# Loading part of a symmetric adjacency matrix and turning 272 blocks of it on chip, with the last four rows summed bank by bank

## The chip, the cores and the metric

The kernel runs on one core of a Trainium2 chip. The metric is the device time of one execution in microseconds (us). The kernel before took 1120.23 us, the median of three runs from 1119.61 to 1123.01 us.

## The reference

Four graph layers, each with a residual and a layer norm, act on x (4096 x 64) with the adjacency matrix adj (4096 x 4096, zeros and ones). The change lies in the first layer:

```
# adj is symmetric by construction, with ones on its diagonal
_a = jnp.logical_or(_a, jnp.swapaxes(_a, -1, -2))
# layer 0
deg = adj.sum(axis=0) + 1.0
dinv = jnp.where(deg > 0, jax.lax.rsqrt(deg), 0.0)
xw = x @ W
z = dinv[:, None] * xw
out = relu(dinv[:, None] * (adj.T @ z + z) + b)
x = layernorm(x + out)
# then: a graph attention layer with 8 heads on the same adjacency, a polynomial of adj of degree 3,
# and a last layer with adj @ x, each followed by layernorm(x + layer(x))
```

## The kernel before, in words

The adjacency is loaded from HBM once, as float32, and kept in SBUF as one byte per element (`adj8`, 32 rows of 128 x 4096; a row here is 128 node rows of the matrix). All later layers read it from there.

**The load stage (layer 0).** A row comes as two halves of 128 x 2048 float32, 1 MB each. Six buffers (`stage`) hold three rows. SyncE issues the 64 loads in order (L383 to L387). Each waits until the buffer's last half has been cast. ScalarE casts the left half of every row to fp8 and sums it for the degree, VectorE the right half (`cast_half`, L502 and L933). VectorE then adds the two partial degrees (`degree`, L939), ScalarE takes the root (`root_of_degree`, L508), VectorE the reciprocal (`inverse_root`, L944). GpSimd makes z of that row: dinv times the row's x @ W, split in three bfloat16 parts (L453 to L458), and the self loop's term with the bias (L461, L462). TensorE waits for z of row j, adds the self loop of row j-1 (`add_loop`, L735), and multiplies the 32 blocks of row j with the three parts of z: 96 products of 128 x 128 by 64 columns (L741 to L754). They sum into four PSUM banks, eight blocks of 64 columns each. In the last row a bank is reported as soon as its eight blocks are done (`bank_summed`).

Ahead of this TensorE transposes x in four groups and multiplies it with the first weights (L715 to L732), through banks 4 to 7. VectorE copies these products out while it casts the first four rows (L968). The weight sums for the attention layer (`score_weights`, L948) stand after row 8 in VectorE's queue. GpSimd keeps two sets of z parts, so it may be two rows ahead of TensorE (`rows_free`).

**Behind the load stage.** ScalarE and VectorE empty the four banks and do the layer norm, bank by bank (`evacuate`, `add_input`, `centre`, `square_sums`, `scale_x1`). TensorE runs ten filler products (`keep_busy`, L763), transposes the result and multiplies it with the second weights (`features`, L768). Score rows go through HBM. Then the mask stage begins on ScalarE (L614), which with what follows takes the rest of the span.

Every engine works through its own queue in the order in which the code stands; semaphores order the queues among each other. There is no planner.

Of the kernel before, what the change touches and what calls it, by code (L numbers as in the profile page):

```python
# [22 lines left out]
P = 128  # L23
# [16 lines left out]
def on_dve(k):  # L40

    part, whole = DVE_SHARE
    return (k + 1) * part // whole > k * part // whole

# [29 lines left out]
def graph_layers(nc, x, adj, w0, b0, w1, att_self, att_neigh, bias1, w2, out, sc_rows, sc_x):  # L74
# [18 lines left out]
    with ExitStack() as ctx:  # L93
# [11 lines left out]
        deg2 = sb("deg2", [P, 2, T])  # L105
# [40 lines left out]
        z_res = aux[:, T * F:T * F + 2 * F].rearrange("p (a f) -> p a f", f=F)  # L146
        z_part = aux[:, T * F + 2 * F:T * F + 5 * F].bitcast(BF16).rearrange("p (u q f) -> p u q f", u=2, q=3)
# [30 lines left out]
        deg_ready = sem("deg_ready")  # L178
        stage_read_act = sem("stage_read_act")
# [74 lines left out]


# [123 lines left out]
        def _(sp):  # L379
# [59 lines left out]
        def _(pool):  # L439
# [3 lines left out]
                                    base=0, pattern=[[-1, P]], channel_multiplier=1).then_inc(const_ready, 1)  # L443

            pool.wait_ge(w_loaded, 16 * 6)
            for j in range(T):
                u, t = j % 2, slice(j, j + 1)
                d = dinv[:, t].unsqueeze(2).to_broadcast([P, 1, F])
# [5 lines left out]
                chain.do(nc.gpsimd.tensor_copy(z_part[:, u, 0:1, :], xw[:, t, :]))  # L454
                chain.do(nc.gpsimd.tensor_tensor(z_res[:, 0:1, :], xw[:, t, :], z_part[:, u, 0:1, :], ALU.subtract))
                chain.do(nc.gpsimd.tensor_copy(z_part[:, u, 1:2, :], z_res[:, 0:1, :]))
                chain.do(nc.gpsimd.tensor_tensor(z_res[:, 1:2, :], z_res[:, 0:1, :], z_part[:, u, 1:2, :], ALU.subtract))
                nc.gpsimd.tensor_copy(z_part[:, u, 2:3, :], z_res[:, 1:2, :]).then_inc(z_ready, 1)  # L458

                r = root[:, t].unsqueeze(2).to_broadcast([P, 1, F])  # L460
                chain.do(nc.gpsimd.tensor_tensor(z_res[:, 0:1, :], b0_b[:, :].unsqueeze(1), r, ALU.mult))  # L461
                nc.gpsimd.tensor_tensor(xw[:, t, :], xw[:, t, :], z_res[:, 0:1, :], ALU.add).then_inc(loop_ready, 1)  # L462
# [19 lines left out]
        def _(act):  # L482
# [19 lines left out]
            def cast_half(j):  # L502

                act.wait_ge(stage_loaded[2 * j % STAGES], 16 * (2 * j // STAGES + 1))
                nc.scalar.activation(adj8[:, j, 0:NH], stage[2 * j % STAGES], ACT.Copy, scale=ONE_FP8, accum_out=deg2[:, 0, j:j + 1])\  # L505
                    .then_inc(stage_read_act, 1)
# [5 lines left out]
            copy_transposed(x_tr, 0, 1)  # L512
            copy_transposed(x_tr, 1, 2)
            cast_half(0)
            copy_transposed(x_tr, 2, 3)
            copy_transposed(x_tr, 3, 4)
            root_of_degree(0)
            for j in range(1, T):
                if j == T - 4:
                    act.wait_ge(prod_done, GROUPS)  # L520
                cast_half(j)
                root_of_degree(j)
# [177 lines left out]
        def _(pe):  # L700
# [40 lines left out]
            for j in range(T):  # L741
# [3 lines left out]
                for it in range(T):  # L745
                    for q in range(3):
                        last = nc.tensor.matmul(bank[it // 8][:, (it % 8) * F:(it % 8 + 1) * F],  # L747
                                                adj8[:, j, it * P:(it + 1) * P].bitcast(FP8), z_part[:, j % 2, q, :],
                                                start=(j == 0 and it % 8 == 0 and q == 0), stop=(j == T - 1), skip_group_check=True)
                    if j == T - 1 and it % 8 == 7 and it < T - 1:  # L750
                        last.then_inc(bank_summed, 1)
                if j == T - 1:
                    last = add_loop(j)
                last.then_inc(rows_free, 1)  # L754

# [167 lines left out]
        def _(dve):  # L923
# [9 lines left out]
            def cast_half(j):  # L933
                h = 2 * j + 1
                dve.wait_ge(stage_loaded[h % STAGES], 16 * (h // STAGES + 1))
                v.tensor_scalar(adj8[:, j, NH:2 * NH], stage[h % STAGES], ONE_FP8, 0.0, ALU.mult, ALU.add,  # L936
                                accum_out=deg2[:, 1, j:j + 1]).then_inc(stage_read_dve, 1)

            def degree(j):  # L939
                dve.wait_ge(stage_read_act, j + 1)  # L940
                dve.wait_ge(stage_read_dve, j + 1)
                v.tensor_tensor(deg[:, j:j + 1], deg2[:, 0, j:j + 1], deg2[:, 1, j:j + 1], ALU.add).then_inc(deg_ready, 1)  # L942
# [19 lines left out]
            for j in range(T):  # L962
                if j == T - 4:
                    dve.wait_ge(prod_done, GROUPS)
                cast_half(j)
                if j < GROUPS:
                    dve.wait_ge(prod_done, j + 1)
                    v.tensor_copy(xw[:, 8 * j:8 * j + 8, :].rearrange("p a f -> p (a f)"), bank[6 + j % 2][:, :]).then_inc(prod_copied, 1)  # L968
                degree(j)
                inverse_root(j)  # L970
                if j == 8:
# [379 lines left out]
```

## Time and profile before

| | |
|---|---|
| median of three runs | 1120.23 us |
| the profiled execution's own time | 1119.85 us |
| its span | 1118.1 us |
| mean granted TensorE clock | 0.879 |
| TensorE / weight loads / VectorE / ScalarE / GpSimd busy | 838.7 / 763.0 / 943.4 / 906.5 / 88.2 us |
| adjacency loads | 64 of 1 MB each, 12.7 us from issue to landing |
| bytes read from HBM | 85.79 MB |
| load stage | from the start to about 185 us |
| first mask of the attention layer | at 211 us |

The profile is one execution on the chip. Times count from the start of the span. PE is TensorE, PEld its weight loads, DVE VectorE, ACT ScalarE, POOL GpSimd, SP SyncE. In a row of instructions stand the start, the duration, the engine, the line of the kernel, the operation, the tile that it writes and those that it reads, the shapes and the count; in brackets stand the engine's idle time before it and what ended it.

### The profile page before, as it was taken

The numbers are of one execution on the slowest core, as the hardware profiler recorded it, in microseconds if no ns is written. First come the engines' busy times: TensorE is split into PE (matmuls) and PEld (weight loads), VectorE is DVE, ScalarE is ACT, GpSimd is POOL, SyncE is SP. The second block draws the span as 40 slices with busy tenths as digits, with TensorE's granted clock in tenths as the row PEclk, the third lists the DMA queues.
The fourth block names the chain that finished last, engine by engine and source line by source line (L and its number), as shares of the span: only waits on it lengthen the run. The fifth ranks groups of instructions, "written<-read, shape, count | busy, mean of one in ns | idle before, by whom it ended". The sixth has DMA issues, their size and how long they took to land.

```text
span 1118.1 us, 37721 instructions
## 1 busy us (share of the span) xinstructions
PE 838.7 (75%) x16966; PEld 763.0 (68%) x16966; DVE 943.4 (84%) x1050; ACT 906.5 (81%) x514; POOL 88.2 (8%) x270
## 2 busy tenths in 40 slices
PE   4877776566766666775767755767569999999996
PEld 4777775466766666775767755667558888887885
DVE  3564556799999999999999999999977776779898
ACT  3444434799999999999999998999958787887885
POOL 1443432000000000000000004010000000000000
PEclk7988988789798797888888877988879999999999
DMA  9999991400202002001010020010000000000001
GB/s 329 416 415 417 416 417 52 174 3 3 77 3 78 4 4 77 3 3 79 3 77 3 4 79 3 3 45 3 2 1 1 1 1 1 1 1 1 1 6 33
DMA packets 21745, 90.50 MB, mean 81 GB/s; under 512 B 11217, under 2 KB 11473, under 8 KB 12369
## 3 DMA queue, kind: packets, MB, share of 16 engines
q1 hardware_dynamic: 20688, 87.82, 19.8%
q8 instruction: 142, 2.33, 0.9%
q10 hardware_dynamic: 896, 0.20, 0.1%
q14 instruction: 19, 0.15, 0.0%
HBM read 85.79 MB, written 2.23 MB: 79 GB/s over the span
## 4 chain that ended last, share of the span: by engine, by line
DVE 30%; PE 25%; ACT 16%; issue 14%; DMA 13%; SPq 1%; DVEq 0%; ACTq 0%; POOL 0%; POOLq 0%
PE bank L863 17%; DMA big<-in_adj_dram 13%; ACT big L614 10%; DVE big L1086 9%; DVE big L1095 7%; ACT low L614 5%; PE bank L826 3%; DVE ring L1190 2%; DVE adj L936 2%; PE bank L877 2%; DVE low L1065 1%; DVE low L1086 1%; PE bank L874 1%; PE bank L834 1%; DVE low L1074 1%
## 5 line engine op out<-in xcount | busy, mean ns | idle before, releaser
L614 ACT ACTIVATE big<-big,low 128x4096 fp8e4<-128x4096 f32 x108 | 394.6, 3696 | 13.8 <-PE bank L826 11.6
L826 PE MATMUL bank<-low,big 128*128 128x54 bf16 x6656 | 243.7, 197 | 143.7 <-DVE big L1086 133.7
L826 PEld LDWEIGHTS bank<-low,big 128*128 128x128 fp8e4 x6656 | 222.7, 103 | 154.2 <-issue 153.2
L1086 DVE TENSOR_TENSOR big<-big,adj 128x1024 int32<-128x1024 int32 x208 | 254.1, 1245 | 6.7 <-ACT big L614 4.0
L863 PE MATMUL bank<-ring,rhs 128*128 128x512 f32 x1024 | 247.2, 396 | 4.9 <-DVE ring L1190 2.4
L637 ACT ACTIVATE ring<-adj 128x2048 fp32r<-128x2048 fp8e4 x114 | 212.9, 1910 | 34.1 <-PE bank L863 33.9
L1095 DVE TENSOR_SCALAR big<-big,low 128x4096 uint8<-128x4096 f32 x100 | 234.5, 2345 | 1.3 <-DVE low L1112 0.7
L863 PEld LDWEIGHTS bank<-ring,rhs 128*128 128x128 f32 x1024 | 189.3, 189 | 48.3 <-DVE ring L1190 6.5
L1190 DVE CAST ring<-adj 128x2048 fp32r<-128x2048 fp8e4 x142 | 171.2, 1223 | 37.5 <-PE bank L863 36.9
L614 ACT ACTIVATE low<-big,low 128x4096 fp8e4<-128x4096 f32 x48 | 177.3, 3693 | 0.0
L834 PE MATMUL bank<-low,adj 128*128 128x54 bf16 x4096 | 173.7, 198 | 2.8 <-issue 2.3
L834 PEld LDWEIGHTS bank<-low,adj 128*128 128x128 fp8e4 x4096 | 147.6, 103 | 4.1 <-issue 4.0
L936 DVE TENSOR_SCALAR_CACHE_REDUCE adj<-big 128x2048 uint8<-128x2048 f32 x32 | 73.1, 2286 | 76.9 <-DMA big<-in_adj_dram 76.7
L747 PE MATMUL bank<-low,adj 128*128 128x64 bf16 x3072 | 111.3, 203 | 5.5 <-issue 5.3
L747 PEld LDWEIGHTS bank<-low,adj 128*128 128x128 fp8e4 x3072 | 110.5, 106 | 6.2 <-issue 6.1
L826 PE MATMUL bank<-low 128*128 128x54 bf16 x1536 | 53.4, 193 | 45.9 <-DVE low L1086 44.8
L510 ACT ACTIVATE root<-deg 128x1 f32<-128x1 f32 x32 | 6.5, 203 | 94.1 <-DVE deg L942 94.1
L826 PEld LDWEIGHTS bank<-low 128*128 128x128 fp8e4 x1536 | 48.6, 101 | 49.3 <-issue 48.8
L505 ACT ACTIVATE adj<-big 128x2048 uint8<-128x2048 f32 x32 | 60.6, 1895 | 6.6 <-DMA big<-in_adj_dram 6.6
L1086 DVE TENSOR_TENSOR low<-low,adj 128x1024 int32<-128x1024 int32 x48 | 58.7, 1223 | 1.6
L738 PE MATMUL bank<-low,ident 128*128 128x64 f32 x64 | 14.4, 307 | 35.1 <-POOL low L458 35.1
L468 POOL MEMSET low<- 128x512 f32 x1 | 0.5, 524 | 452.7 <-DVE low L1118 452.7
(140 smaller groups left out, 547.2 us busy)
## 6 DMA issues: line engine op xcount, KB each, us to landing
big<-in_adj_dram SPq DMA_DIRECT2D x64, 1024.0 KB, 12.7
big<-scratch_rows SPq DMA_DIRECT2D x7, 2048.0 KB, 8.3
big<-scratch_rows SPq DMA_DIRECT2D x3, 512.0 KB, 3.9
feat<-in_x_dram SPq DMA_DIRECT2D x2, 512.0 KB, 5.7
scratch_x<-big SPq DMA_DIRECT2D x4, 256.0 KB, 2.8
big<-scratch_x SPq DMA_DIRECT2D x1, 1024.0 KB, 5.8
out_dram<-feat SPq DMA_DIRECT2D x8, 128.0 KB, 2.0
low<-in_L_gnn_weight_dram SPq DMA_DIRECT2D x8, 16.0 KB, 2.5
```

The source lines that it names most:

```text
L505: nc.scalar.activation(adj8[:, j, 0:NH], stage[2 * j % STAGES], ACT.Copy, scale=ONE_FP8, accum_out=deg2[:, 0, j:j + 1])\
L614: nc.scalar.activation(mask[k % RING].bitcast(FP8), s_row[e], ACT.Sigmoid, bias=k_cur[:, k:k + 1], scale=STEP, saturate=False).then_inc(cm ...
L637: nc.scalar.activation(slot(n), slot_source(n), ACT.Copy).then_inc(conv_act, 1)
L747: last = nc.tensor.matmul(bank[it // 8][:, (it % 8) * F:(it % 8 + 1) * F], adj8[:, j, it * P:(it + 1) * P].bitcast(FP8), z_part[:, j % 2, ...
L826: last = nc.tensor.matmul(bank[SUM_BANKS[e][it // PER_BANK]][:, c0:c0 + C3], m8[:, it * P:(it + 1) * P], g[:, jt, e, :, :].rearrange("p q ...
L834: last = nc.tensor.matmul(bank[4 + t // 2 % 2][:, t % 2 * C3:(t % 2 + 1) * C3].rearrange("p (m c) -> p m c", c=D + 1), adj8[:, j, t * P:(t ...
L863: last = nc.tensor.matmul(bank[c][:, :], rhs[:, j, :, :].rearrange("p e f -> p (e f)"), slot(n)[:, a, 512 * b:512 * (b + 1)], start=(j == ...
L877: last = nc.tensor.matmul(bank[c][:, k * P + a * F:k * P + (a + 1) * F], moved[:, m % 2, (2 * k + a) * P:(2 * k + a + 1) * P], fold[:, 0 i ...
L936: v.tensor_scalar(adj8[:, j, NH:2 * NH], stage[h % STAGES], ONE_FP8, 0.0, ALU.mult, ALU.add, accum_out=deg2[:, 1, j:j + 1]).then_inc(stage ...
L1086: v.tensor_tensor(m32, m32, a32, ALU.bitwise_and).then_inc(mask_ready, 1)
L1095: v.tensor_scalar(mask[k % RING].bitcast(U8), s_row[e], n_cur[:, k:k + 1], ONE_FP8, ALU.is_gt, ALU.mult)\
L1190: v.tensor_copy(slot(n), slot_source(n)).then_inc(conv_dve, 1)
```

## The change

The adjacency is symmetric, so the block (i, j) is the transpose of the block (j, i). The kernel after loads rows 0 to 3 whole, rows 4 to 11 from column 512 on, and rows 12 to 31 from column 1536 on: 752 of 1024 blocks. The other 272 are turned on chip. A turn (i, q) makes the four blocks 4q to 4q+3 of row i out of the four rows 4q to 4q+3: TensorE multiplies each with an identity in bfloat16 (`turner`) into one of the banks 4 to 7, and ScalarE (even turns) or VectorE (odd turns) brings the 512 columns to `adj8` with the sum for the degree. There are 68 turns. `plan_turns` gives each step (row of TensorE's loop) its turns; with these constants they are four in each of the steps 2 to 18 and none in the others. In a step they stand behind the blocks 3, 7, 11 and 15 of TensorE's row.

The order of the casts is written by steps: in step s ScalarE and VectorE cast row s+1 (`LEAD` 1, up to step 10) or row s+2 (from step 11, which casts two), and then empty the turns of step s. The weight sums and the first two product copies move ahead of VectorE's first cast; all four copies of transposed x move ahead of ScalarE's. The degree is a sum over two to five partial sums. GpSimd has eight sets of z parts instead of two, and takes rows 22 to 31 in pairs. The last four rows are summed bank by bank: bank 0 of rows 28 to 31, then bank 1 of them, and so on, with the last five self loops ahead of the last bank.

```diff
+LEAD = [1] * 11 + [2] * 21
+TURNS_OF_STEP = 4
+WIDTHS = (0, 4), (4, 8), (12, 20)
+def first_block(j):
+    return max(first for first, rows in WIDTHS if j >= first)
+def plan_turns(t, quad):
+    known_at = [next(s for s in range(t) if s + LEAD[s] >= i) for i in range(t)]
+    pending, plan = [], []
+    for s in range(t):
+        loaded = s + LEAD[s]
+        before = s - 1 + LEAD[s - 1] if s else -1
+        for q in range(t // quad - 1):
+            if before < quad * q + quad - 1 <= loaded:
+                pending += [(i, q) for i in range(quad * q + quad, t) if first_block(i) > quad * q]
+        pending.sort()
+        due = sum(known_at[i] <= s + 1 for i, q in pending)
+        n = max(due, TURNS_OF_STEP)
+        plan.append(pending[:n])
+        pending = pending[n:]
+    return plan
...
+        def half_of_row(j, c):
+            w = (N - first_block(j) * P) // 2
+            return slice(N - (2 - c) * w, N - (1 - c) * w)
+        def rows_known(s):
+            return range(0 if s == 0 else s + LEAD[s - 1], min(T, s + LEAD[s] + 1))
...
-                sp.dma_start(stage[h % STAGES], adj_t[j][:, c * NH:(c + 1) * NH]).then_inc(stage_loaded[h % STAGES], 16)
+                cols_of = half_of_row(j, c)
+                sp.dma_start(stage[h % STAGES][:, 0:cols_of.stop - cols_of.start], adj_t[j][:, cols_of]).then_inc(stage_loaded[h % STAGES], 16)
...
-            for j in range(T):
+            for j, n in [(j, 1) for j in range(SINGLE)] + [(j, 2) for j in range(SINGLE, T, 2)]:
...
-                pool.wait_ge(rows_free, j + 3)
-                pool.wait_ge(dinv_ready, j + 1)
+                if j + n > 8:
+                    pool.wait_ge(rows_free, j + n - 4)
+                pool.wait_ge(dinv_ready, j + n)
...
+            def leave_turned(n):
+                i, q = TURNS[n]
+                act.wait_ge(turned, n + 1)
+                nc.scalar.activation(adj8[:, i, QW * q:QW * (q + 1)], bank[4 + n % 4][:, :], ACT.Copy,
+                                     scale=ONE_FP8, accum_out=deg_part[:, i, 2 + q:3 + q]).then_inc(turn_left_act, 1)
...
+            for s in range(T):
+                for j in rows_known(s):
...
+                    cast_half(j)
+                    root_of_degree(j)
+                for n in range(TURNS_BY_STEP[s], TURNS_BY_STEP[s + 1]):
+                    if n % 2 == 0:
+                        leave_turned(n)
...
+            def turn(n):
+                i, q = TURNS[n]
...
+                pe.wait_ge(stage_read_act, QUAD * (q + 1))
+                pe.wait_ge(stage_read_dve, QUAD * (q + 1))
+                if n >= 4:
+                    pe.wait_ge(turn_left_dve if n % 2 else turn_left_act, (n - 4) // 2 + 1)
+                for r in range(QUAD):
+                    last = nc.tensor.matmul(bank[4 + n % 4][:, r * P:(r + 1) * P], adj8[:, QUAD * q + r, i * P:(i + 1) * P].bitcast(FP8), turner,
+                                            start=True, stop=True)
+                last.then_inc(turned, 1)
...
+            for j in range(T - LAST_ROWS):
                 pe.wait_ge(z_ready, j + 1)
                 if j >= 1:
                     add_loop(j - 1)
                 for it in range(T):
...
+                    last = row_block(j, it)
+                    here = len(TURN_PLAN[j])
+                    for n in range(min(here, it * here // HALF), min(here, (it + 1) * here // HALF)):
+                        turn(TURNS_BY_STEP[j] + n)
                 last.then_inc(rows_free, 1)
+            for b in range(GROUPS):
+                if b == GROUPS - 1:
+                    for j in range(T - LAST_ROWS - 1, T):
+                        add_loop(j)
+                for j in range(T - LAST_ROWS, T):
+                    if b == 0:
+                        pe.wait_ge(z_ready, j + 1)
+                    for it in range(8 * b, 8 * b + 8):
+                        last = row_block(j, it)
+                if b < GROUPS - 1:
+                    last.then_inc(bank_summed, 1)
+                else:
+                    last.then_inc(rows_free, LAST_ROWS)
...
+                turns = turns_of_row(j)
+                if turns >= 1:
+                    dve.wait_ge(turn_left_act, (turns + 1) // 2)
+                if turns >= 2:
+                    dve.wait_ge(turn_left_dve, turns // 2)
+                v.tensor_reduce(deg[:, j:j + 1], deg_part[:, j, 0:2 + first_block(j) // QUAD], AX_X, ALU.add).then_inc(deg_ready, 1)
...
+            score_weights()
+            copy_product(0)
+            copy_product(1)
+            for s in range(T):
+                for j in rows_known(s):
...
+                    cast_half(j)
+                    if j == 0:
+                        copy_product(2)
+                    degree(j)
+                    inverse_root(j)
+                    if j == 0:
+                        copy_product(3)
+                for n in range(TURNS_BY_STEP[s], TURNS_BY_STEP[s + 1]):
+                    if n % 2 == 1:
+                        leave_turned(n)
```

## Rows read from the trace of the kernel before

**Rows 1.** The span in 40 slices: granted TensorE clock in tenths, GB/s moved.
```profile
PEclk7988988789798797888888877988879999999999
...
GB/s 329 416 415 417 416 417 52 174 3 3 77 3 78 4 4 77 3 3 79 3 77 3 4 79 3 3 45 3 2 1 1 1 1 1 1 1 1 1 6 33
```

**Rows 2.** The chain of waits in the load stage: start, us, what.
```profile
20.56 2.31 DVE adj L936 x2
22.88 12.76 DMA big<-in_adj_dram
...
174.83 2.31 DVE adj L936 x2
```

**Rows 3.** Groups by line: busy us, mean ns, idle before and its releaser.
```profile
L936 DVE TENSOR_SCALAR_CACHE_REDUCE adj<-big 128x2048 uint8<-128x2048 f32 x32 | 73.1, 2286 | 76.9 <-DMA big<-in_adj_dram 76.7
```

**Rows 4.** TensorE in 5 us windows: window, length, busy (count), clock, DMA share, GB/s.
```profile
95.00:100.00 5.00, 5.00 (x98) 0.51 1.01 421
```

**Rows 5.** Timeline of one row through the engines, and the next row's products.
```profile
98.47 2.29 DVE L936 TENSOR_SCALAR_CACHE_REDUCE adj<-big 128x2048 uint8<-128x2048 f32 x1 [1.98 <-DMA big<-in_adj_dram]
...
100.86 0.16 DVE L942 TENSOR_TENSOR deg<-deg 128x1 f32<-128x1 f32 x1
...
101.29 0.16 DVE L946 RECIPROCAL dinv<-root 128x1 f32<-128x1 f32 x1 [0.27 <-ACT root L510]
101.63 0.29 POOL L453 TENSOR_TENSOR low<-low,dinv 128x64 f32<-128x64 f32 x1 [1.78 <-DVE dinv L946]
...
104.16 0.43 PE L738 MATMUL bank<-low,ident 128*128 128x64 f32 x2 [1.04 <-POOL low L458]
104.32 2.95 PEld L747 LDWEIGHTS bank<-low,adj 128*128 128x128 fp8e4 x96
...
104.53 0.32 POOL L462 TENSOR_TENSOR low<-low 128x64 f32<-128x64 f32 x1 [0.18 <-POOL low L461]
...
109.29 4.50 PEld L747 LDWEIGHTS bank<-low,adj 128*128 128x128 fp8e4 x96
```

**Rows 6.** Timeline: issue of the last small weight, a product copy, the weight sums' first and last.
```profile
5.41 0.45 ACTq L493 DMA_DIRECT2D low<-in_L_gnn_att_neigh_dram  x1
...
17.77 0.69 DVE L968 COPY low<-bank 128x512 f32<-128x512 f32 x1
...
59.93 0.20 DVE L955 TENSOR_TENSOR low<-low 64x64 f32<-64x64 f32 x1
...
62.13 0.29 DVE L959 COPY low<-low 128x256 f32<-128x256 f32 x1
```

**Rows 7.** DMA issues by line: count, KB each, median us from issue to landing.
```profile
big<-scratch_x SPq DMA_DIRECT2D x1, 1024.0 KB, 5.8
...
low<-in_L_gnn_att_neigh_dram ACTq DMA_DIRECT2D x1, 32.0 KB, 9.4
```

**Rows 8.** Timeline from TensorE's last product of layer 0 to the first mask.
```profile
185.05 0.48 PE L738 MATMUL bank<-low,ident 128*128 128x64 f32 x2
185.37 2.32 PE L766 MATMUL bank<-adj 128*128 128x512 fp8e4 x10
190.24 0.66 PE L710 MATMUL bank<-ident,big 128*128 128x128 f32 x4 [2.56 <-DVE big L1004]
...
200.39 2.44 PE L773 MATMUL bank<-low,big 128*128 128x160 f32 x16 [0.25 <-ACT big L500]
...
211.03 10.91 ACT L614 ACTIVATE big<-big,low 128x4096 fp8e4<-128x4096 f32 x3 [0.35 <-ACT low L601]
```

**Rows 9.** Timeline of TensorE's weight loads in the mask stage, 54 columns each.
```profile
226.91 0.88 PEld L826 LDWEIGHTS bank<-low 128*128 128x128 fp8e4 x32 [2.12 <-issue]
...
227.72 0.51 PEld L834 LDWEIGHTS bank<-low,adj 128*128 128x128 fp8e4 x16
...
228.16 0.88 PEld L826 LDWEIGHTS bank<-low,big 128*128 128x128 fp8e4 x32
```

**Rows 10.** Groups on GpSimd by line and form: a product of 1536 elements.
```profile
L375 POOL TENSOR_TENSOR feat<-feat,low 128x1536 f32<-128x1536 f32 x1 | 4.8, 4815 | 25.3 <-DVE low L1174 25.3
```

More of the change, by code:

```diff
@@ L252, in graph_layers, with turns_of_row @@
         block = ctx.enter_context(nc.Block())
+        QUAD, SINGLE, LAST_ROWS = 4, 22, 4
+        QW = QUAD * P
+        TURN_PLAN = plan_turns(T, QUAD)
+        TURNS = [turn for turns in TURN_PLAN for turn in turns]
+        TURNS_BY_STEP = [sum(len(turns) for turns in TURN_PLAN[:s]) for s in range(T + 1)]
+        def half_of_row(j, c):
+            w = (N - first_block(j) * P) // 2
+            return slice(N - (2 - c) * w, N - (1 - c) * w)
+        def turns_of_row(j):
+            return max((n + 1 for n, (i, q) in enumerate(TURNS) if i == j), default=0)
+        def rows_known(s):
+            return range(0 if s == 0 else s + LEAD[s - 1], min(T, s + LEAD[s] + 1))
         SUM_BANKS = (2, 3, 0, 1), (6, 7, 0, 1)
@@ L456, in _ @@
[L456 to L462, printed above, removed]
+                chain.do(nc.gpsimd.tensor_copy(part[:, :, 0, :], xw[:, t, :]))
@@ L739, in add_loop, with row_block @@
                                         start=False, stop=(j == T - 1), skip_group_check=True)
-            for j in range(T):
+            def turn(n):
+                i, q = TURNS[n]
+                if n == 0:
+                    pe.wait_ge(turner_ready, 1)
+                    pe.wait_ge(tr_copied, GROUPS)
+                    pe.wait_ge(prod_copied, GROUPS)
+                pe.wait_ge(stage_read_act, QUAD * (q + 1))
[6 more added lines that the diff above has]
+                last.then_inc(turned, 1)
+            def row_block(j, it):
+                for q in range(3):
+                    last = nc.tensor.matmul(bank[it // 8][:, (it % 8) * F:(it % 8 + 1) * F],
+                                            adj8[:, j, it * P:(it + 1) * P].bitcast(FP8), z_part[:, j % 8, q, :],
+                                            start=(j == 0 and it % 8 == 0 and q == 0), stop=(j == T - 1), skip_group_check=True)
+                return last
+            for j in range(T - LAST_ROWS):
                 pe.wait_ge(z_ready, j + 1)
@@ L960, in score_weights, with copy_product @@
                 dve.sem_inc(w1_ready, 1)
[L962 to L971, printed above, removed]
-                    score_weights()
+            def copy_product(m):
+                dve.wait_ge(prod_done, m + 1)
+                v.tensor_copy(xw[:, 8 * m:8 * m + 8, :].rearrange("p a f -> p (a f)"), bank[6 + m % 2][:, :]).then_inc(prod_copied, 1)
+            score_weights()
[3 more added lines that the diff above has]
+                for j in rows_known(s):
+                    if j == T - 4:
+                        dve.wait_ge(prod_done, GROUPS)
+                    cast_half(j)
[3 more added lines that the diff above has]
+                    inverse_root(j)
+                    if j == 0:
+                        copy_product(3)
+                for n in range(TURNS_BY_STEP[s], TURNS_BY_STEP[s + 1]):
+                    if n % 2 == 1:
+                        leave_turned(n)
             dve.wait_ge(dinv_ready, T)
```

65 lines of the change are left out of this document (36 added, 29 removed).

## The prediction

> **What bounds the kernel now.** I read the 40 slices first. The core moves 415 to 417 GB/s in slices 2 to 6 of 28 us each and almost nothing later [rows 1]. So the change can act on the load stage only, the first fifth of the span. The chain of waits says who sets the pace there: it alternates a load of 12 to 14 us (eleven of them after the first) with a cast on VectorE, from row 1's at 20.56 to row 31's at 174.83 [rows 2]. The groups agree: VectorE's 32 casts took 73.1 us, and before them it idled 76.7 us for the transfer [rows 3]. So a row takes (174.83 - 20.56)/30 = 5.14 us for 2.097 MB, 408 GB/s. TensorE is next in line: a row's 96 products take 2.95 us at the full clock and 0.27 us for the self loop ahead of them, 3.23 us in all, 63% of the row's time [rows 5].
>
> **The transfer.** Of 1024 blocks of 64 KB, 272 go. Rows 4 to 11 become 28 blocks (1.835 MB, 4.5 us at 408 GB/s), rows 12 to 31 become 20 blocks (1.311 MB, 3.2 us). After row 1 there are 688 blocks left, so the last row would land at 20.56 + 688 x 65,536 B / 408 GB/s = 131.1 us instead of 174.8. That alone is worth 43.7 us if nothing else is late. Three things are.
>
> **TensorE.** 272 turning products of 128 columns are added, four to a turn, 68 turns, four a step in steps 2 to 18 (17 steps). The trace has no bf16 product of 128 columns. Bounds: 30.7 ns of a 64-column one (2.95/96) and 232 ns of a 512-column one [rows 5, 8]. On the line between them 128 columns cost 59.5 ns, a turn 0.24 us. A wait that is already met costs about 0.04 us: 16 products of 54 columns with a wait took 0.44 us from start to start, against 0.40 by the 25.3 ns of the 32 before them [rows 9]. I take 0.30 us a turn; the bounds make it 0.16 to 0.97. A step is then 3.23 + 4 x 0.30 = 4.4 us with turns, 3.23 without; in total 123 us. The Trainium skill, "TensorE: Matmul & The Clock Gate", section "Part 1: The HAM clock gate", measures 56 ns between such products when warm. By that figure a turn is an estimated 0.22 us and the 68 are 5 us cheaper. No row here shows it.
>
> **VectorE and ScalarE.** A full row takes VectorE 2.39 us from cast to degree and 0.59 us for degree and inverse root, with ScalarE's root between [rows 5]. Scaled by columns a row of 28 blocks is 2.7 us, of 20 blocks 2.2 us. From the inverse root's end to TensorE's next start is 2.71 us (101.45 to 104.16), GpSimd's six operations [rows 5]. A turn's 512 columns leave PSUM for about 0.69 us as the copy of a product does, 0.77 us with the accumulator read [rows 5, 6]. VectorE takes the odd turns, ScalarE the even ones. GpSimd's eight operations last 3.22 us a row (101.63 to 104.85) and stay under a step [rows 5]; from row 22 on it takes pairs.
>
> **A new loop.** VectorE casts row s+1 and then waits for the turns of step s, which lie in the first half of TensorE's row s. Behind that wait in its queue stands the cast of row s+2, and for that row wait GpSimd and TensorE. The fourth turn ends 0.27 + 48 x 0.0307 + 4 x 0.30 = 2.95 us into the row, its evacuation at 3.8 us. Then come 2.7 us of row s+2 and 2.71 us to TensorE. Two steps cost 9.2 us, one 4.62 us, as long as one row is known ahead (steps 2 to 10). With two rows ahead (from 11) the same path is spread over three steps, under 3 us, and TensorE's 4.4 us is the step. In steps 6 and 10 the first turn also waits for the cast of the row that completes its quad, about 0.45 us each.
>
> **The start.** Score weights and two product copies now stand ahead of VectorE's first cast. The last of the small weights lands 9.4 us after its issue at 5.41 [rows 6, 7], at 14.8. The 2.5 us of weight sums [rows 6] go to 17.4, the copies to 18.8, the cast to 21.2, a third copy and the inverse root to 22.5, and TensorE starts row 0 at 25.2. The three rows of buffers cover the later first cast. Moving the weights is worth nothing, and loses up to 2 us if they land later. Row 0 runs at the low clock, as it does now: 98 products filled 5.00 us where the granted clock was 0.51 [rows 4]. So row 1 starts at 30.2 and row 2 at 33.6.
>
> **The sum.** Row 11 starts at 33.6 + 9 x 4.62 + 0.9 = 76.1, row 19 at 76.1 + 8 x 4.4 = 111.3. From step 19 there are no turns, and the casts run free. By then they were held back, so only rows 21 to 23 are in the buffers. The last evacuation is at 106.9 + 3.8 = 110.7. Row 21 is cast by 112.3, and only then is row 24 requested. A lone load of 1 MB took 5.8 us [rows 7] where 408 GB/s would make it 2.6, so 3.2 us are latency and row 24 takes 6.4 us. Rows 25 to 31 follow at 3.2 us, and the last row's cast and root take 2.2 us: the inverse root of row 31 comes at 112.3 + 6.4 + 22.4 + 2.2 = 143.3. A pair costs GpSimd more. 1472 more elements cost 4.5 us in a big product [rows 10], so six operations with 64 more each cost about 1 us more: 3.7 us, z at 147.0.
>
> **Bank by bank.** With that order TensorE has left, once the last z is there, 24 products of row 31 (0.74 us), three banks of four rows (288 products, 8.85 us) and five self loops (1.35 us): 10.9 us. It ends at 158.0. TensorE's own work would have ended at 111.3 + 9 x 3.23 + 13.2 = 153.6, so the end waits 4.4 us for the transfer. Before, TensorE ended at 185.5 [rows 8]. The gain comes behind the end: bank 0's normalization no longer stands between TensorE and the transposes. Before, the ten filler products began at 185.37, the transposes at 190.24 (VectorE was late) and the third feature block at 200.39, 10.6 us ahead of the first mask at 211.03 [rows 8]. Now the filler ends at 2.4 us after the end, transposes, copies, features and score rows of two blocks at full clock take 8.8 us, and the mask comes 2.4 + 8.8 + 10.6 = 21.8 us after the end, instead of 25.5. The order is worth 3.7 us behind the end and costs 6 us where the last z sets it.
>
> First mask at 158.0 + 21.8 = 179.8 instead of 211.0, a gain of 31.2 us. Everything after it is untouched. The profiled execution took 1119.85 us (span 1118.1, 1.75 us around it), 0.38 us under the median of 1120.23. Forecast: 1119.85 - 31.2 = 1088.65, 1089 us.
>
> **The rivals.**
> 1. The transfer stays the bound. If turns are cheap and evacuations early, the casts keep up and the last row lands at 131.1, its z at 137.0, the end at 148.0, the mask at 169.8: 1079 us. For it: TensorE is 37% idle now. Against it: the loop above must shrink from 4.62 to 4.5 us, and 4.4 to 3.2 us, a turn then costing nothing.
> 2. The turns' handshake. If TensorE also waits out one evacuation a step, because four banks and two engines are too few, 17 x 0.77 = 13 us are added: 1102 us. For it: VectorE has 3.7 of 4.4 us filled in steps 11 to 18. Against it: a bank has a whole step before its next use.
> 3. The clock. At the low level a row is 96 x 51 ns + 0.3 = 5.2 us, a turn 0.54 us, a step with turns 7.35 us, the stage 17 x 7.35 + 15 x 5.2 = 203 us, the end 228, no gain behind it: 1163 us, slower. It turns into a loss from 45% of TensorE's stage at low level (31 of 71 us). For it: rows at either level alternate now, 2.95 and 4.50 us [rows 5]. Against it: where TensorE is busy through, in the last slices, the clock is at 9 tenths or more [rows 1], and its idle stretches become few here.
> 4. The clock falls in half of the steps with turns, as they cycle through four banks with short stalls: 8.5 x 2.95 = 25 us more, 1113 us. The same page of the Trainium skill, section "A second HAM failure mode: psum-queue depth-cycling", says that cycling through banks makes the clock oscillate. The trace before has no such cycling to test it on.
> 5. The change doesn't do what it says: 64 loads remain, and if their number and not their bytes sets the stage, the last z stays at 174.83 + 2.98 + 2.71 = 180.5. The bank order then ends TensorE at 191.4 and the mask at 213.2: 1122 us. Against it: six loads are in flight at a time, which covers the 3.2 us of latency of each.
>
> **How the numbers follow.** Forecast with its own spread of 1081 to 1097 (turn of 0.24 to 0.40 us, landing of the small weights, one to four low rows): 0.62. Rival 1: 0.12. Rival 2: 0.14. Rival 3: 0.04. Rival 4: 0.05. Rival 5: 0.03. The range of 1076 to 1106 leaves out rivals 3 to 5 and a little of the rest. A measurement tells 0.3% (3.4 us) from no change: faster 0.93, within 0.03, slower 0.04.
>
> **What would show it.** TensorE's row starts: 4.6 us apart in rows 3 to 11, 4.4 us in 12 to 18, 3.2 us after. The DMA rate below 400 GB/s through the middle of the stage, and full from about 115 us. VectorE's evacuations waiting for TensorE, not TensorE for them. A wait of TensorE for GpSimd within the last four rows. Granted clock 0.95 or more from row 2. First mask at 180 us. It is wrong if the transfer rate stays at 415 GB/s to the last load, if a turn takes over 0.5 us, or if the clock stays near 0.88.

## The result, and the profile after

The changed kernel takes 1105.01 us, the median of four runs from 1100.32 to 1110.53 us, against 1120.45 us for the kernel before, run on the same chip. The ratio is 0.9862 with a 95% interval of 0.9815 to 0.991. The gain is 15.4 us where 31.2 us were forecast. The profiled execution is the shortest of the four: 1100.32 us, span 1098.5 us, granted clock 0.894; the median lies 4.7 us above it, and no trace shows where the slower ones lose that. Lines in this section are those of the changed kernel.

The 40 slices come first, as in [rows 1].
```profile
PEclk7999999788897898987878877888779999999999
...
GB/s 334 410 293 306 301 214 61 121 3 64 18 3 80 3 2 79 3 79 3 3 79 4 3 79 2 22 26 4 2 1 1 1 1 1 1 1 1 1 5 34
```
Slices 3 to 5 fell from 415 to about 300 GB/s: the stage is no longer bound by the transfer. The group of VectorE's casts agrees (busy, mean ns, idle before and its releaser): 12.4 us of waiting for DMA are left of the 76.7 in [rows 3].
```profile
L1042 DVE TENSOR_SCALAR_CACHE_REDUCE adj<-big 128x1280 uint8<-128x1280 f32 (+2 forms) x32 | 54.9, 1714 | 12.4 <-DMA big<-in_adj_dram 12.4
```
What took over? The table of waits from 20 to 175 us (who waited for whom, total us, times, longest) names something that is not an engine:
```profile
PE bank L830 <- issue: 21.0, 14, 2.4
...
DVE adj L1042 <- DMA big<-in_adj_dram: 12.4, 10, 2.1
...
PE bank L823 <- issue: 4.2, 4, 1.5
```
L830 is a row's product, L823 a turn. "issue" means that the engine waited for nothing that the profile shows: no semaphore, no buffer. TensorE stood still 18 times, 25.2 us in all. The same table of the kernel before, over the same stretch, has less of it:
```profile
PE bank L747 <- issue: 5.3, 5, 1.6
```
TensorE's timeline shows what such a stall looks like. L808 is the self loop, which opens every step.
```profile
86.56 0.43 PE L808 MATMUL bank<-low,ident 128*128 128x64 f32 x2 [0.19 <-POOL low L516]
...
87.18 0.39 PE L823 MATMUL bank<-low,adj 128*128 128x128 bf16 x4
87.41 0.51 PE L830 MATMUL bank<-low,adj 128*128 128x64 bf16 x12
...
90.53 0.41 PE L808 MATMUL bank<-low,ident 128*128 128x64 f32 x2
...
93.07 1.16 PE L830 MATMUL bank<-low,adj 128*128 128x64 bf16 x34
96.37 0.58 PE L830 MATMUL bank<-low,adj 128*128 128x64 bf16 x14 [2.15 <-issue]
96.79 0.41 PE L808 MATMUL bank<-low,ident 128*128 128x64 f32 x2
...
99.34 1.48 PE L830 MATMUL bank<-low,adj 128*128 128x64 bf16 x45
102.87 0.25 PE L830 MATMUL bank<-low,adj 128*128 128x64 bf16 x3 [2.05 <-issue]
102.99 0.41 PE L808 MATMUL bank<-low,ident 128*128 128x64 f32 x2
```
One step without a stall takes 3.97 us (86.56 to 90.53), the next two take 6.26 and 6.20 us. Both stalls fall in the middle of 48 like products, of which every operand had been there since the first. A missing row or a missing bank would have stopped the first of them.

The stage's windows (length, TensorE busy and products, clock, DMA share, GB/s) say when it happens:
```profile
75.00:100.00 25.00, 20.69 (x583) 1.00 0.96 345
100.00:130.00 30.00, 22.86 (x657) 1.00 0.76 244
130.00:150.00 20.00, 14.10 (x388) 0.91 1.02 413
150.00:175.00 25.00, 24.91 (x735) 1.00 0.07 28
```
While the DMA engines are busy TensorE stands still for a sixth to a third of the time, mostly at the full clock; once the last row has landed it is busy through. The DMA table for 75 to 130 us has the suspect, the queue that brings instructions (packets, MB, share):
```profile
q8 instruction: 10, 0.16, 1.1%
```
Its packets are 16,384 bytes each, 256 instructions of 64 bytes, which is 128 products with their weight loads. 1240 products in those 55 us are 124 a packet. In the trace of DMA packets one starts at 93.90 and one at 100.45; the two stalls above end at 96.37 and 102.87, 2.5 and 2.4 us later. While rows move, packets start 4.1 to 7.0 us apart, most of them some 6.3; after 150 us they start 3.5 to 4.1 us apart, which is the time that TensorE takes for 128 pairs.

The places of the stalls tell more. Count every instruction of TensorE in the trace: weight loads, products, waits and register instructions. 17 of the 18 stalls, 24.4 of the 25.2 us, end 193 or 194 places behind a multiple of 256, wherever that falls in a row, and each of them 2.2 to 2.6 us after a packet's start. All five of the kernel before, and below all six of e8 and all ten of e12, end at the same places. The one left over, 0.78 us, stands in front of a turn of step 6. A late row or a full bank would not keep to this count; a block of 256 instructions does.

Behind the stage the timeline answers to [rows 8]. L871 is the filler, L684 the first mask:
```profile
172.75 2.32 PE L871 MATMUL bank<-adj 128*128 128x512 fp8e4 x10
...
174.91 0.60 PE L780 MATMUL bank<-ident,big 128*128 128x128 f32 x4
...
183.37 2.44 PE L878 MATMUL bank<-low,big 128*128 128x160 f32 x16 [0.25 <-ACT big L558]
...
194.02 3.71 ACT L684 ACTIVATE big<-big,low 128x4096 fp8e4<-128x4096 f32 x1 [0.35 <-ACT low L671]
```
TensorE ends its sums at 172.75 instead of 185.37, the mask comes 21.3 us later instead of 25.7. That is 17.0 us earlier. What follows the mask took 904.5 us of the span here and 907.1 before, a difference between executions (others below lie between 904 and 909). The two make up the 19.5 us between the two profiled executions.

### The profile page after: what moved, and what is told of

The parts are those of the page before. It is cut to its first block, busy times and chain, and to the rows that moved or that the text cites. A ratio compares the mean times of both kernels' runs of the same rounds, so it can differ in the third digit from the quotient of the medians.

```text
span 1098.5 us, 38411 instructions
## 1 busy us (share of the span) xinstructions
PE 840.7 (77%) x17238; PEld 771.1 (70%) x17238; DVE 946.3 (86%) x1118; ACT 913.9 (83%) x582; POOL 81.3 (7%) x231
## 3 DMA queue, kind: packets, MB, share of 16 engines
HBM read 67.96 MB, written 2.23 MB: 64 GB/s over the span
## 4 chain that ended last, share of the span: by engine, by line
DVE 35%; PE 31%; issue 13%; ACT 12%; DVEq 1%; POOL 0%; ACTq 0%; POOLq 0%
PE bank L968 17%; DVE big L1223 11%; DVE big L1214 11%; ACT big L684 6%; PE bank L830 5%; ACT low L684 4%; PE bank L931 3%; DVE ring L1318 3%; PE bank L982 2%; DVE low L1214 1%; DVE low L1193 1%; PE bank L979 1%; PE bank L939 1%; DVE low L1202 1%; DVE low L1285 1%
## 5 line engine op out<-in xcount | busy, mean ns | idle before, releaser
L684 ACT ACTIVATE big<-big,low 128x4096 fp8e4<-128x4096 f32 x108 | 394.8, 3696 | 11.3 <-PE bank L931 9.0
L931 PEld LDWEIGHTS bank<-low,big 128*128 128x128 fp8e4 x6656 | 226.5, 104 | 150.7 <-issue 150.3
L684 ACT ACTIVATE low<-big,low 128x4096 fp8e4<-128x4096 f32 x48 | 177.3, 3694 | 0.0
L939 PEld LDWEIGHTS bank<-low,adj 128*128 128x128 fp8e4 x4096 | 148.1, 103 | 0.0
L830 PE MATMUL bank<-low,adj 128*128 128x64 bf16 x3072 | 113.3, 196 | 23.9 <-issue 21.0
L830 PEld LDWEIGHTS bank<-low,adj 128*128 128x128 fp8e4 x3072 | 106.6, 101 | 27.2 <-issue 24.1
L1042 DVE TENSOR_SCALAR_CACHE_REDUCE adj<-big 128x1280 uint8<-128x1280 f32 (+2 forms) x32 | 54.9, 1714 | 12.4 <-DMA big<-in_adj_dram 12.4
L564 ACT ACTIVATE adj<-big 128x1280 uint8<-128x1280 f32 (+2 forms) x32 | 46.3, 1446 | 0.2 <-DMA big<-in_adj_dram 0.2
L1049 DVE TENSOR_SCALAR_CACHE_REDUCE adj<-bank 128x512 uint8<-128x512 f32 x34 | 23.2, 688 | 25.9 <-PE bank L823 25.8
L571 ACT ACTIVATE adj<-bank 128x512 uint8<-128x512 f32 x34 | 20.1, 591 | 19.3 <-PE bank L823 19.0
## 6 DMA issues: line engine op xcount, KB each, us to landing
big<-in_adj_dram SPq DMA_DIRECT2D x8, 1024.0 KB, 12.3
```

The lines of the kernel that those rows point to most:

```text
L564: nc.scalar.activation(adj8[:, j, cols_of], stage[2 * j % STAGES][:, 0:cols_of.stop - cols_of.start], ACT.Copy, scale=ONE_FP8, accum_out=d ...
L684: nc.scalar.activation(mask[k % RING].bitcast(FP8), s_row[e], ACT.Sigmoid, bias=k_cur[:, k:k + 1], scale=STEP, saturate=False).then_inc(cm ...
L931: last = nc.tensor.matmul(bank[SUM_BANKS[e][it // PER_BANK]][:, c0:c0 + C3], m8[:, it * P:(it + 1) * P], g[:, jt, e, :, :].rearrange("p q ...
L939: last = nc.tensor.matmul(bank[4 + t // 2 % 2][:, t % 2 * C3:(t % 2 + 1) * C3].rearrange("p (m c) -> p m c", c=D + 1), adj8[:, j, t * P:(t ...
L1042: v.tensor_scalar(adj8[:, j, cols_of], stage[h % STAGES][:, 0:cols_of.stop - cols_of.start], ONE_FP8, 0.0, ALU.mult, ALU.add, accum_out=de ...
L1049: v.tensor_scalar(adj8[:, i, QW * q:QW * (q + 1)], bank[4 + n % 4][:, :], ONE_FP8, 0.0, ALU.mult, ALU.add, accum_out=deg_part[:, i, 2 + q: ...
```

## The experiments

Theory F: TensorE's instructions come through the DMA engines that also bring the rows, and a block of them comes late while these are loaded. Theory H: the handshake of turns and evacuations (rival 2 of the prediction). From e8 on a theory D stands against F: the stalls come with rows that land late. Times are medians; the kernel before took 1120.1 to 1121.5 us beside them.

**e1_quiet.** From row 3 on, only 64 columns of each half row are loaded; the casts and all else run over the full width.
```diff
+wide = cols_of.stop - cols_of.start if j < 3 else 64
-sp.dma_start(stage[..][:, 0:cols_of.stop - cols_of.start], adj_t[j][:, cols_of])
+sp.dma_start(stage[..][:, 0:wide], adj_t[j][:, cols_of.start:cols_of.start + wide])
```


> The change with its traffic taken away: from row 3 on every load brings only 64 columns of its half row (the rest of the adjacency is left out; casts, turns and products keep their full sizes on what lies in the buffers). Theory F (TensorE's instructions are fetched in blocks of 16 KB over the same DMA engines, and a fetch under the adjacency traffic comes later than TensorE runs through a block): the idle stretches of TensorE that the trace puts down to issue, 25 us between 20 and 175 us in the change, fall under 3 us, TensorE ends layer 0 at about 150 us instead of 172.8, time about 1077 us. Theory H (the turns' handshake between TensorE and the two engines that empty the banks sets the step): traffic does not matter, the idle stretches stay, time within 5 us of the change's 1100 to 1110.

1073.19 us, ratio 0.9577 [0.956, 0.9594]. No stall named "issue" is left in the stage; TensorE ends 119.2 us after its row 0 (27.48 to 146.70), in the change 148.6. All turns and evacuations are still there, so H falls. The windows and the fetch in 75 to 130 us:
```profile
75.00:100.00 25.00, 24.81 (x713) 1.00 0.10 22
100.00:130.00 30.00, 30.00 (x951) 1.00 0.12 27
```
```profile
q8 instruction: 13, 0.21, 1.6%
```
1664 products instead of 1240, and again 128 a packet.

**e2_no_turns.** Every row is loaded whole; the bank order stays.
```diff
-WIDTHS = (0, 4), (4, 8), (12, 20)
+WIDTHS = ((0, 32),)
```


> The change with every row loaded whole and no turn; order of the casts, eight sets of z parts, pairs on GpSimd, early weight sums and the bank order stay. My prediction's fifth rival priced this: the last z at 181.5, TensorE's end at 192.4, first mask at 213.7, time 1122 us, so 2 to 3 us slower than before. If instead the new order alone carries the gain: below 1112 us.

1123.78 us, ratio 1.0025 [1.0012, 1.0038]: a little slower than before. TensorE ends at 194.76 and the mask comes 21.3 us later (216.03). As the prediction put it for its fifth rival (191.4 and 1122 us), the bank order alone loses where the last z sets the end. The turning gains time without it too: e14, which turns and keeps the order by rows, takes 1108.09 us.

**e3_row_order.** The last four rows row by row, as before the change.
```diff
-for j in range(T - LAST_ROWS):
+for j in range(T):
...
-for b in range(GROUPS):
...
```


> The change with the last four rows summed row by row as before. The bank order was priced at 3.7 us behind TensorE's end where TensorE and not the last z sets that end, as it does in the trace of the change: so 3 to 4 us slower than the change, the end at the same place, the first mask 25 us behind it. If the last z had set the end, the row order would be up to 2 us faster instead.

1113.05 us, ratio 0.9933 [0.9909, 0.9958], 8 us slower than the change. But row 0 starts at 27.61 instead of 24.16, since the small weights landed later; e14 repeats this without that.

**e4_three_in_flight.** SyncE lets three loads be under way instead of six.
```diff
+if h >= 3:
+    sp.wait_ge(stage_loaded[(h - 3) % STAGES], 16 * ((h - 3) // STAGES + 1))
```


> The change with at most three half-row loads under way (each load also waits for the landing of the third before it), six buffers as before. Theory F with a fetch that stands behind all that is queued: half the queue, TensorE's issue stretches fall from 25 us to 12 or less, time 8 us or more below the change. Theory F with a fetch that is slowed by any traffic, however little is queued: stretches stay at 20 to 25 us, time within 4 us of the change's. Theory H: no difference either.

1102.17 us, ratio 0.9833 [0.9814, 0.9851]; 26.7 us of stalls. A shorter queue of loads does not help.

**e5_two_pieces** and **e6_120_rows.** Each load as two: by columns, and by partitions (120 and 8).
```diff
-sp.dma_start(stage[..][:, 0:w], adj_t[j][:, cols_of])
+for a in range(2):                 # e5: w is half the width
+    sp.dma_start(stage[..][:, a * w:(a + 1) * w], ...)
+for p0, p1 in (0, 120), (120, 128): # e6
+    sp.dma_start(stage[..][p0:p1, ...], adj_t[j][p0:p1, cols_of])
```


> Every half-row load is split in two of half as many columns (2.5 KB of a partition at a time instead of 5 KB from row 12 on). Theory F (TensorE's instructions come through the same DMA engines as the rows, and a block of them waits behind the rows' packets): the time of one fetch hangs on how long the packets ahead of it are. If that counts, the fetch interval falls from 6.3 towards 5 us, the issue stalls from 25 to 10 to 18 us, the time to 1090 to 1098. If only the number of bytes ahead counts, nothing changes: 1100 to 1108 with 25 us of stalls. SyncE has twice as many issues, which costs nothing at these rates. Rival (the stalls have nothing to do with the DMA engines): no change either. I hold no change the likelier.

> Every half-row load is split in its partitions 0 to 119 and 120 to 127. If that leaves one of the 16 DMA engines less loaded and the instruction blocks pass through it, the fetch interval falls below 6.3 us and the stalls below 25 us: 1085 to 1098. If the blocks are spread over all engines, or the load on each stays even, 1100 to 1110 with 22 to 27 us of stalls. The second is the likelier.

e5: 1101.48 us, ratio 0.9811 [0.9791, 0.983], 27.9 us of stalls: packets of half the size do not help. e6: 1174.98 us, ratio 1.0468 [1.045, 1.0487], a miss of 65 us: split so, the rows moved at 210 to 300 GB/s with the engines some 95% busy, and the casts waited for them (table of waits):
```profile
DVE adj L1045 <- DMA big<-in_adj_dram: 56.1, 17, 8.3
```

**e7_late_weights.** The attention layer's weight sums go from VectorE's front to behind step 22.
```diff
-score_weights()
...
+if s == 22:
+    score_weights()
```


> The weight sums of the attention layer go back from VectorE's front to behind step 22. TensorE's row 0 no longer waits for the last small weight: it starts at 21 to 23 us whichever way the weights land, instead of 24 to 28. The stage is set by TensorE's stream from there on, so its end and the first mask come 2 to 5 us earlier, at 168 to 172 and 189 to 193: 1098 to 1103 against the change's median of 1105, with a spread under 6 us instead of 10. The 2.5 us of sums in VectorE's queue at step 22 cost nothing, since it is ahead of TensorE there. If the start did not matter (the stage set by the landing of the rows), the end would stay at 173 to 176.

1100.03 us, ratio 0.9817 [0.9796, 0.9838]. In the profiled execution row 0 starts at 20.86 and the mask comes at 190.34, 3.3 and 3.7 us earlier than in the change. The medians differ by 5 us, but the five runs spread over 8 us (1096.66 to 1104.75), the two intervals overlap, and e4 and e5 without this edit come within 2.2 us of this median. A gain over the change is likely and not shown here; the same edit on the order by rows (e3 to e14) gains 5.0 us, with intervals that just do not touch.

**e8_other_traffic** and **e9_double_traffic.** As e1, and beside each small load one copy (two in e9) of 128 x 512 from HBM to an unused place in HBM.
```diff
+sp.wait_ge(traffic[m % 4], 16 * (m // 4))
+sp.dma_start(sc_x..[:, m % 4 * 512:(m % 4 + 1) * 512], adj_t[j][:, ...]).then_inc(traffic[m % 4], 16)
```


> As e1_quiet (from row 3 on only 64 columns of each half row are loaded), and beside each of these a copy of 128 x 512 float32 from the adjacency in HBM to an unused place in HBM; no computing engine waits for it, and it writes nothing to SBUF. Theory F: the traffic alone makes TensorE's fetch late again, the interval of the instruction packets goes from 3.5 to 5 us back to 5.5 to 6.5, issue stalls of 10 to 25 us return, TensorE ends at 160 to 172 and the time is 1085 to 1100. Rival D (the stalls come with the rows' own landing: data that arrive late, or writes into SBUF beside TensorE's reads): no stalls, end at 147 to 150, 1071 to 1077.

> As e8_other_traffic, with two copies of 128 x 512 from HBM to HBM beside each small load instead of one (the rows of the adjacency are again loaded in 64 columns a half from row 3 on). One copy brought 158 GB/s, DMA engines 61% busy, a fetch interval of 4.4 to 4.8 us, 4.4 us of issue stalls and 1080 us. Theory F with a dose: two copies fill the engines, the interval goes to 5.5 to 6.5 us as in the change, stalls of 12 to 28 us, TensorE's end 155 to 170 us after the start of its row 0 less 25, that is 130 to 145 us after it (149 in the change, 119 with no traffic), time 1088 to 1105. Rival D (the change's stalls come mostly with the rows' own landing in SBUF): the stalls stay under 8 us, time under 1084. A mishap to watch: the small loads stand behind the copies in SyncE's queue, so casts may wait for the transfer; then VectorE's waits for DMA show it.

e8: 1080.39 us, ratio 0.9629 [0.9613, 0.9645]. The engines were 61% busy, packets started 3.4 to 6.1 us apart between 60 and 140 us (most of them 4.4 to 4.8), stalls were 4.4 us: below F's range, above D's. e9: 1121.06 us, ratio 1.0007 [0.9997, 1.0017], inconclusive. The mishap named ahead came: the small loads stood behind the copies, VectorE waited 53.1 us for them, and what TensorE then missed was z. So far traffic alone was not shown to be enough.

**e12_unread_loads** and **e13_unread_half.** As e1, and from row 16 on also loads from HBM into SBUF that nobody reads: e12 two of 128 x 640 per half row (the change's own bytes), e13 one of 128 x 512 (the bytes of e8).
```diff
+sp.dma_start(stage[m % 6][:, 1280:1920], adj_t[j][:, ...]).then_inc(traffic[m % 6], 16)   # e13: 1280:1792
```


> As e1_quiet, but from row 16 on SyncE issues the change's full bytes besides: two loads of 128 x 640 float32 per half row from HBM into SBUF that nobody reads, six in flight at most. No cast waits for them. They run beside TensorE's steps 12 to about 26. Theory F in either form (traffic on the DMA engines, or the writes into SBUF, make the fetch late): in that stretch the fetch interval goes to 5.5 to 6.5 us, issue stalls of 8 to 18 us return, TensorE's end goes from 119 us after its row 0 to 127 to 137, time 1081 to 1092. Rival (the change's stalls come from rows that arrive late): no stalls, end at 119, 1071 to 1076.

> As e12_unread_loads with one load of 128 x 512 per half row, the bytes of e8_other_traffic's copies, but into SBUF instead of HBM. If the load on the DMA engines is what counts, about half busy: interval 4 to 4.8 us and 0 to 4 us of stalls, 1073 to 1078. If writing into SBUF is what counts, intervals of 5.5 us or more and 5 to 10 us of stalls, 1078 to 1084. The first is the likelier.

e12: 1088.22 us, ratio 0.9712 [0.969, 0.9734], 15.0 us over e1. The waits of TensorE from 20 to 150 us, the windows and the fetch:
```profile
PE bank L839 <- issue: 9.9, 9, 2.1
...
PE bank L832 <- issue: 1.5, 1, 1.5
```
```profile
75.00:100.00 25.00, 23.17 (x655) 1.00 0.88 294
100.00:130.00 30.00, 22.35 (x672) 1.00 0.97 336
```
```profile
q8 instruction: 10, 0.16, 1.2%
```
The stalls are back in the stretch with traffic, 11.4 us, with ten packets in 55 us as in the change. Its timeline has one in front of a turn whose blocks had been cast long before:
```profile
104.83 0.51 PE L839 MATMUL bank<-low,adj 128*128 128x64 bf16 x12
106.81 0.38 PE L832 MATMUL bank<-low,adj 128*128 128x128 bf16 x4 [1.47 <-issue]
```
e13: 1074.92 us, ratio 0.959 [0.9555, 0.9626], no stall:
```profile
75.00:100.00 25.00, 24.80 (x721) 1.00 0.56 160
100.00:130.00 30.00, 30.00 (x952) 1.00 0.65 189
```
```profile
q8 instruction: 13, 0.21, 1.6%
```
This settles D: data that nobody waits for bring the stalls. Writing into SBUF is not what counts either, since e13 writes there without a stall and e8, to HBM, had some. What the stalls follow is how busy the DMA engines are, and not in proportion: at 56 to 65% nothing is lost, at 69% (e8, same windows) 4.4 us, at 88 to 97% TensorE gets through a fifth fewer products (1327 for 1664). The load on HBM was not varied by itself. Casts in e12 also waited 13.1 us for small loads queued behind the big ones, so not all of its 15 us need be the fetch.

The places counted above show how traffic acts. The table has the time from TensorE's passing such a place to the next packet's start, while the traffic ran (us):

| run | DMA engines busy, 75 to 130 us | place to packet's start | "issue" stalls of the stage |
|---|---|---|---|
| e1 | 10 to 12% | 0.1 to 0.9 | 0 |
| e13 | 56 to 65% | 0.2 to 1.5 | 0 |
| e8 | 69% | 0.4 to 3.1 | 4.4 |
| e12 | 88 to 97% | 2.4 to 3.9 | 11.4 |
| the change | 76 to 96% | 1.7 to 4.4 | 25.2 |

In these stretches TensorE passed the next place 2.2 us after the packet's start at the earliest, and 128 pairs last 3.9 us (some 4.3 with turns among them). So a packet that starts more than some 1.7 to 2.1 us after the place (an estimate: 3.9 or 4.3 less 2.2) comes too late. This fits a block that is asked for as the place is passed; the request itself is not in the trace.

**e10_fewer_waits** and **e11_more_turns.** e7, without waits of turns that an earlier turn has already made; and that with rows 20 to 31 loaded from column 2560 on (92 turns, 656 blocks).
```diff
+if n == 0 or q > max(known for _, known in TURNS[:n]):
     pe.wait_ge(stage_read_act, QUAD * (q + 1))
     pe.wait_ge(stage_read_dve, QUAD * (q + 1))
-WIDTHS = (0, 4), (4, 8), (12, 20)
+WIDTHS = (0, 4), (4, 8), (12, 8), (20, 12)     # e11 only
```


> e7_late_weights, and a turn waits for the casts of its four rows only where no earlier turn has (about 120 of TensorE's waits go, each an instruction of its own of 64 bytes, 0.47 of a 16 KB block). Theory F: 0.47 blocks less to fetch, at 3.9 to 6.3 us a block, is 1.8 to 3.0 us: median 1097 to 1098.5 against 1100.0. If waits that are already met cost TensorE 0.04 us each besides, up to 4.8 us: 1095. Rival (instructions other than products are no load on the fetch): 1100.

> e10_fewer_waits with more of the matrix turned: rows 20 to 31 loaded from column 2560 on, 92 turns instead of 68, 656 blocks loaded instead of 752. By theory F a block of 64 KB less saves 0.16 us of transfer, and a us of transfer less gives TensorE 0.38 us (1 - 3.9/6.3), so 96 blocks are worth 5.9 us; 24 more turns of nine instructions are 0.84 blocks, 3.3 us: 2.6 us better than e10, 1093 to 1097. If transfer time counted in full, it would be 12 us better (1085); if the turns alone counted, 5 us worse (1102).

e10: 1099.32 us, ratio 0.981 [0.9796, 0.9824]; from row 0 to the mask 169.7 us against e7's 169.5. The forecast gain of 1.5 us or more is not shown, and the rival is as likely. e11: 1099.46 us, ratio 0.982 [0.9806, 0.9833]. Its profile has 8.9 us of stalls on L831 instead of 17.1, and its mask comes at 186.85, 166.0 us after row 0; but what follows took 909.0 us in that execution, and the median shows no gain over e10. Of the kernels that load all that is needed, e7, e10 and e11 have the lowest medians, some 5 us under the change's; an order among them, or against e4 and e5, is not shown.

**e14_late_row_order.** e7 with the edit of e3.

> e7_late_weights with the last four rows row by row instead of bank by bank, so that the start no longer blurs the comparison. By e2 and e3 the mask comes 25.7 to 27.8 us after TensorE's end by rows and 21.3 by banks, and the end hardly moves: 4.4 to 6.5 us slower than 1100.0, 1104 to 1107. By the prediction's terms it would be 3.7 us slower where the last z does not set the end (1103.7), and 2.3 us faster where it does (1097.7).

1108.09 us, ratio 0.9885 [0.9865, 0.9906]: 8.1 us slower than e7. So the bank order is worth about 8 us here, over half of the change's gain. 6.2 us of it lie behind TensorE's end: the mask comes 27.5 us after it (172.72 to 200.24). TensorE's timeline there:
```profile
172.72 2.32 PE L860 MATMUL bank<-adj 128*128 128x512 fp8e4 x10
179.10 1.11 PE L780 MATMUL bank<-ident,big 128*128 128x128 f32 x4 [4.06 <-DVE big L1122]
180.90 2.50 PE L867 MATMUL bank<-low,big 128*128 128x160 f32 x8 [0.69 <-ACT big L558]
```
VectorE comes late with the first bank, TensorE idles 4 us, and then its transposes and features run at half rate (1.11 and 2.50 us; with the bank order 0.60 and 1.35): the granted clock was 0.50 from 179 to 182 us here, 1.00 there. The other 2 to 3 us lie ahead of the end and were not traced to a cause.

## Why the prediction was wrong

**The step that failed** is TensorE's: "A step is then 3.23 + 4 x 0.30 = 4.4 us with turns, 3.23 without". It priced products by their duration and left out that their instructions have to arrive. Rows 2 to 18 came 5.32 us apart (32.65 to 123.13) where 4.57 were forecast, and rows 19 to 24, without turns, 4.63 us (123.13 to 150.89) where 3.23 were. The stalls are 25.2 us. TensorE's own work was priced too high: without stalls (e1) a step takes 3.94 us with turns and 3.05 without, and from row 2 to the end it is 110.8 us (35.89 to 146.70) where 153.6 - 33.6 = 120.0 were forecast. The change needs 140.1 us for that (32.65 to 172.75): the stalls, and some 4 us more, of which the clock makes up an estimated 3.4 (it was granted at 0.83 for 20 us, from 55 to 65 and from 130 to 140, and e1 had 1.00 there). Row 2 started 1.0 us early, and the 4.4 us that TensorE was to wait for the transfer went. With 140.1 - 110.8 = 29.3 and 120.0 - 110.8 = 9.2 that is 29.3 - 9.2 - 1.0 - 4.4 = 14.7, and the end came 14.75 us late (172.75 for 158.0). So an error that has nothing to do with the stalls, 9.2 us too much for TensorE's own work, hid a part of them; that the median still lies in the range of 1076 to 1106 is luck. The mask then came at 194.0 for 179.8.

The new loop, priced at 4.62 us a step in rows 2 to 10, was shorter: 4.34 us in e1, with 2.9 us of waits of TensorE for GpSimd in all. In the change these waits were 0.9 us after row 0's.

The sign of it stood in the trace of before, as 5.3 us of "issue" in the waits of TensorE and eight instruction packets in 55 us at 417 GB/s. There it cost little, since TensorE waited for rows anyway. The prediction read "63% of the row's time" as 37% to spare; part of that was what hid the fetch. The Trainium skill, "Runtime: NRT & Kernel Launch", section "Instruction fetch mechanics", says that instructions come in 16 KB blocks of 256 by a DMA queue, and that this is hidden by the slow pace of issue. The block size agrees with the trace. The hiding does not hold here: it held in e13 and after 150 us of the change, not beside 300 to 400 GB/s.

That gives an estimate of what a saved transfer is worth. A block of 128 pairs costs TensorE some 6.3 us beside a full transfer and 3.9 us without, so a microsecond of transfer removed would give back 1 - 3.9/6.3, some 0.38 us, and the forecast's 43.7 us of transfer 17 us, of which the turns' own instructions take a part. The one run priced by it, e11, did not show its 2.6 us in the median, so the figure is not shown.

**The turn** took 0.23 us from start to start (87.18 to 87.41), near the interpolated 0.24 and not the 0.30 taken; e1's steps say 0.22, a quarter of 3.94 - 3.05. The Trainium skill's 56 ns a product ("TensorE: Matmul & The Clock Gate", "Part 1: The HAM clock gate") would make it 0.22: the trace agrees.

**Evacuations** took 688 ns on VectorE, as forecast, and 591 ns on ScalarE, a little less, and waited for TensorE (25.8 and 19.0 us), not TensorE for them: rival 2 fell here and in e1.

**The start**: row 0 at 24.16 for 25.2 in the profiled run. But "moving the weights is worth nothing" was wrong: the last small weight lands 8.8 us after its issue in this execution, 5.9 (e5) to 12.3 us (e7) in others, and row 0 waits for it, now that TensorE is the bound. With landings of 12.2 and 12.3 us row 0 starts at 27.61 in e3 and, with the weights moved, at 20.86 in e7.

**Behind the end**: 21.3 us for 21.8, and e2's loss as priced for the fifth rival. The value of the order was undersized: 3.7 us said, about 8 measured.

**The other rivals.** Rival 1 fell: the rate dropped to about 300 GB/s. Rivals 3 and 4 fell: the granted clock was 1.00 from 75 to 130 us with banks cycled and stalls of 2 us, and 0.98 from row 2 to the end. The oscillation of rival 4, which the Trainium skill describes ("TensorE: Matmul & The Clock Gate", section "A second HAM failure mode: psum-queue depth-cycling"), did not come. Rival 5 fell: the bytes read from HBM went from 85.79 to 67.96 MB, and VectorE's last cast from 174.83 to 153.55.

## What to carry to other kernels

Where an engine runs many short instructions, count them: 128 pairs of weight load and product are one 16 KB packet through the same DMA engines as the data, and with these some 90% busy a packet came only every 5.5 us here (e12), where TensorE uses one up in 3.9. Count along the stream, too: stalls that keep to one place in every 256 instructions point to the fetch. Look in the waits for "issue" in the middle of a run of like instructions, in the kernel before already, and do not take idle time of such an engine beside a full transfer for time to spare. Trading bytes for instructions then pays less than the bytes suggest; how much less is an estimate here (a third), not a measurement.

## What was not expected of the hardware

Between 65% and 88% busy DMA engines the fetch goes from free to 5.5 us a packet (e13, e12), with e8's 69% in between. Neither the number of loads in flight (e4) nor the size of their packets (e5) moved it. What holds a packet's start back is not seen: the trace has its start and its length (0.9 to 1.7 us, mostly about 1, loaded or not), not when it was asked for. Splitting a load into 120 and 8 partitions cut the transfer's rate by a quarter to a half (e6).
